# Other banks for group 0's second expert layers, reordered instructions in turns 0 to 2, masks and z copies ahead of centring and squares

## The edit

In turn 0 and 1, TensorE runs `r_products(0, 1)` behind the qs products of group 1 instead of ahead of them. The masks of group 1 come ahead of `centre_a(0)` on VectorE, the first two z copies ahead of `a_square(0)` on ScalarE; in the loop the fourth mask comes ahead of `centre_h`, and two z copies ahead of `h_square`. The second layers of group 0's experts 0 to 3 go to `ob` instead of `ring`, and its router to `om[0]` instead of `zb[1]`; the products, copies and waits of turn 1 are ordered anew around this. In the loop, `qs_copy(g + 1, 0)` of ScalarE closes a turn instead of opening the next, which is the same order.

```diff
-        ROUTER_BANKS = [(zb[1], zb[1])] + [(ring[0], ring[1])] * (G - 3) + [(tb, tb), (om[1], om[1])]
+        ROUTER_BANKS = [(om[0], om[0])] + [(ring[0], ring[1])] * (G - 3) + [(tb, tb), (om[1], om[1])]
...
         TURN_H2_BANKS = (ring, ring, zb)
+        FIRST_H2_BANKS = (ob, ob, zb)
...
 
             qs_copy(1, 0)
             qs_copy(1, 1)
-            a_square(0)
             z_copy(1, 0)
             z_copy(1, 1)
+            a_square(0)
             h_square(2)
             z_copy(1, 2)
             z_copy(1, 3)
...
             h_feat_copy(0)
             h1_relu(0, 0)
             h1_relu(0, 1)
+            a_square(1)
             rh_relu(0)
-            a_square(1)
+            h1_relu(0, 2)
             x_copy(4)
             s_feat_copy(2)
+            h2_relu(0, 2)
+            qs_copy(2, 0)
+            l_exp(0)
             h2_relu(0, 0)
-            h1_relu(0, 2)
-            h2_relu(0, 1)
-            l_exp(0)
-            h2_relu(0, 2)
 
             for g in range(2, G - 1):
                 k = g - 1
-                qs_copy(g, 0)
                 qs_copy(g, 1)
+                if g == 2:
+                    h2_relu(0, 1)
                 h_feat_copy(k)
                 h1_relu(k, 0)
                 h1_relu(k, 1)
-                h_square(g + 1)
                 z_copy(g, 0)
                 z_copy(g, 1)
+                h_square(g + 1)
                 z_copy(g, 2)
                 z_copy(g, 3)
                 h2_relu(k, 0)
...
                     x_copy(g + 3)
                 s_feat_copy(g + 1)
                 l_exp(k)
-
-
-            qs_copy(G - 1, 0)
+                qs_copy(g + 1, 0)
+
+
             qs_copy(G - 1, 1)
             h_feat_copy(G - 2)
             h1_relu(G - 2, 0)
...
             qs_copy(1, 0)
             qs_copy(1, 1)
             a_add(0)
-            centre_a(0)
             mask(1, 0)
             mask(1, 1)
+            mask(1, 2)
+            mask(1, 3)
+            centre_a(0)
             h_sums(2)
-            mask(1, 2)
             centre_h(2)
-            mask(1, 3)
             a_variance(0)
             h_variance(2)
             normalise_a(0)
...
             add_logits(0)
             centre_logits(0)
             a_variance(1)
+            qs_copy(2, 0)
             normalise_a(1)
-            qs_copy(2, 0)
 
             for g in range(2, G - 1):
                 k = g - 1
...
                 mask(g, 0)
                 mask(g, 1)
                 mask(g, 2)
+                mask(g, 3)
                 centre_h(g + 1)
-                mask(g, 3)
                 make_probs(k - 1)
                 compare(k - 1)
                 h_variance(g + 1)
...
                     if k == 0:
                         pe.wait_ge(x_copied, 2)
                     elif k >= 2:
-                        pe.wait_ge(h2_made[1], k - 1)
                         pe.wait_ge(l_added, k - 1)
+                        pe.wait_ge(h1_made[1] if k == 2 else h2_made[1], k - 1)
                 elif k >= 3:
                     pe.wait_ge(h2_weighted[2], k - 2)
                 for i in range(2):
...
                         pe.wait_ge(y_added, min(k + 2, G))
                         pe.wait_ge(x_copied, min(k + 3, G))
                         pe.wait_ge(a_ready, k)
+                        if k == 2:
+                            pe.wait_ge(h2_made[1], 1)
                         if k >= 3:
                             pe.wait_ge(o_added, k - 2)
                     else:
...
             def router_hidden(k):
                 pe.wait_ge(h_feat_made, k + 1)
                 if k == 0:
-                    pe.wait_ge(z_copied[1], 2)
+                    pe.wait_ge(z_copied[2], 2)
                 elif k < G - 2:
                     pe.wait_ge(h2_made[1], k + 1)
                 elif k == G - 2:
...
                 elif k < G - 2:
                     pe.wait_ge(z_copied[0], k + 2)
                     pe.wait_ge(z_copied[1], k + 2)
-                    if k == 0:
-                        pe.wait_ge(l_added, 1)
                 elif e == 1:
                     pe.wait_ge(y_added, G)
                     pe.wait_ge(o_added, k - 1)
...
 
             def h2_products(k, e):
                 pe.wait_ge(h1_made[e], k + 1)
-                if k < G - 2 and e == 0:
+                if k == 0 and e == 0:
+                    pe.wait_ge(a_ready, 2)
+                    pe.wait_ge(y_added, 4)
+                    pe.wait_ge(x_copied, 5)
+                elif k < G - 2 and e == 0:
                     pe.wait_ge(h1_made[1], k + 1)
                 elif k < G - 2:
                     pass
...
             z_products(0, 1)
             r_products(0, 0)
             s_transposes(1)
-            r_products(0, 1)
             x_transposes(3)
 
 
             qs_products(1, 0)
             qs_products(1, 1)
+            r_products(0, 1)
             omega_products(1, 0)
             omega_products(1, 1)
             z_products(1, 0)
...
             pe.wait_ge(rest_loaded, REST_LOADED)
             h1_products(0, 0)
             h1_products(0, 1)
+            h1_products(0, 2)
             router_hidden(0)
             x_transposes(4)
             s_transposes(2)
             router_logits(0)
+            h2_products(0, 2)
+            qs_products(2, 0)
             h2_products(0, 0)
             h2_products(0, 1)
-            h1_products(0, 2)
-            h2_products(0, 2)
-            qs_products(2, 0)
 
             for g in range(2, G - 1):
                 k = g - 1
```

More of the change, by code:

```diff
@@ L250, in h2_bank @@
         def h2_bank(k, e, side):
-            return (TURN_H2_BANKS if k < G - 2 else H2_BANKS if k < G - 1 else LAST_H2_BANKS)[e][side][:, layer_cols(k, e)]
+            return (FIRST_H2_BANKS if k == 0 else TURN_H2_BANKS if k < G - 2 else H2_BANKS if k < G - 1 else LAST_H2_BANKS)[e][side][:, layer_cols(k, e)]
         REST_LOADED = 16 * 16
```

## What the kernel has to compute

```python
# tokens: patches of 256 numbers, stride 8 rows
y = einsum('bpi,di->bpd', patches, W) + b
h = layernorm(y) * gamma + beta
# attention, 8 heads
s = layernorm(h)
qs = einsum('bti,hij->bhtj', s, Q)
Omega = einsum('bhtj,buj->bhtu', qs, s) * tril(ones)
es = einsum('hij,buj->bhui', E, s)
h = h + einsum('bhtu,bhui->bti', Omega, es)
# experts: top 2 of 6
f = layernorm(h)
p = softmax(relu(f @ router_w1 + b1) @ router_w2 + b2)
top_w, top_i = top_k(p, 2); routing = softmax(top_w)
h1 = relu(f @ w1[e] + b1[e]); h2 = relu(h1 @ w2[e] + b2[e]); o = h2 @ w3[e] + b3[e]
h = h + sum(o[top_i] * routing)
```

## Baseline

| what | value |
|---|---|
| time, median of 3 runs | 144.93 us (144.9 to 145.53) |
| profiled execution, its own time | 144.59 us |
| span of the profile | 142.8 us |
| TensorE (PE) busy | 128.9 us, 90% |
| VectorE (DVE) busy | 94.4 us, 66% |
| ScalarE (ACT) busy | 72.9 us, 51% |
| GpSimd (POOL) busy | 48.4 us, 34% |
| chain that ended last | PE 67%, DVE 12%, issue 10%, ACT 6%, POOL 3% |
| granted TensorE clock | 1.00 |

### One profiled run, no edit

The page is one execution under the profiler, slowest core; times in us unless marked ns, Lnnn a source line. Parts: engine busy times, 40 slices in busy tenths (PEclk is TensorE's granted clock), DMA queues, the critical chain, the costliest instruction groups (busy, mean ns, idle before and its releaser), DMA issues.

```text
span 142.8 us, 7110 instructions
## 1 busy us (share of the span) xinstructions
PE 128.9 (90%) x3014; PEld 106.4 (74%) x3014; DVE 94.4 (66%) x296; ACT 72.9 (51%) x209; POOL 48.4 (34%) x74
## 2 busy tenths in 40 slices
PE   5979889979969999999999999998998897999991
PEld 4768778757747778878876887697877785887890
DVE  0668366196438588768867775958695788776831
ACT  1322425435683964396429562775367536823720
POOL 7552805707172426242622354045504200020000
PEclk9999999999999999999999999999999999999999
DMA  4634122310000000120003000100010001000111
GB/s 79 135 78 81 10 53 63 76 34 7 0 7 0 5 0 5 33 57 0 5 18 68 5 5 5 27 5 5 5 26 5 5 2 30 5 0 5 30 30 28
DMA packets 12229, 3.69 MB, mean 26 GB/s; under 512 B 9190, under 2 KB 12198, under 8 KB 12198
## 3 DMA queue, kind: packets, MB, share of 16 engines
q1 hardware_dynamic: 12042, 3.15, 11.1%
q10 hardware_dynamic: 156, 0.10, 0.3%
HBM read 2.50 MB, written 0.74 MB: 23 GB/s over the span
## 4 chain that ended last, share of the span: by engine, by line
PE 67%; DVE 12%; issue 10%; ACT 6%; POOL 3%; DVEq 0%; ACTq 0%; POOLq 0%
PE banks L1132 10%; PE banks L1062 8%; PE banks L1289 8%; PE banks L1087 6%; PE banks L1219 5%; PE banks L1030 5%; DVE omega L719 5%; PE banks L1259 5%; PE banks L1115 4%; PE banks L984 4%; PE banks L1204 3%; POOL st L368 2%; ACT h L528 2%; PE banks L1279 2%; PE banks L1043 2%
## 5 line engine op out<-in xcount | busy, mean ns | idle before, releaser
L368 POOL TENSOR_TENSOR st<-st,minus_half 109x4 f32<-109x4 f32 x24 | 24.1, 1010 | 67.2 <-DVE st L656 67.2
L528 ACT ACTIVATE h<-banks,b_sb 128x180 f32<-128x180 f32 x48 | 16.8, 433 | 3.3 <-PE banks L1219 3.2
L1132 PE MATMUL banks<-e_t,z_t 128*64 128x65 f32 (+1 forms) x512 | 18.4, 222 | 0.0
L512 ACT ACTIVATE h<-banks,b_sb 128x360 f32<-128x360 f32 x24 | 12.5, 555 | 10.9 <-PE banks L1204 10.9
L1132 PEld LDWEIGHTS banks<-e_t,z_t 128*45 128x45 f32 (+1 forms) x512 | 16.4, 129 | 2.2 <-issue 2.0
L719 DVE TENSOR_TENSOR omega<-banks,causal 109x360 f32<-109x360 f32 x32 | 15.6, 526 | 3.6 <-PE banks L1087 3.6
L709 DVE COPY qs<-banks 128x360 f32<-128x360 f32 x16 | 8.5, 529 | 11.4 <-PE banks L1062 11.1
L1289 PE MATMUL banks<-w_w,h2w 64*64 64x64 f32 (+1 forms) x768 | 15.1, 218 | 0.1
L474 ACT COPY qs<-banks 128x360 f32<-128x360 f32 x16 | 7.4, 464 | 15.0 <-PE banks L1062 14.6
L1289 PEld LDWEIGHTS banks<-w_w,h2w 64*64 64x64 f32 (+1 forms) x768 | 14.1, 126 | 0.9 <-issue 0.3
L1115 PE MATMUL banks<-omega,s 45*64 45x180 f32 x256 | 13.6, 323 | 1.3 <-DVE omega L719 0.3
(11 more groups left out here) (113 smaller groups left out, 214.4 us busy)
## 6 DMA issues: line engine op xcount, KB each, us to landing
xin<-in_x_dram SPq DMA_DIRECT2D x16, 64.0 KB
out_dram<-hbuf SPq DMA_DIRECT2D x16, 45.0 KB, 1.7
w_w<-in_L_ffn_expert_w_dram SPq DMA_DIRECT2D x5, 96.0 KB, 2.5
xin<-in_x_dram SPq DMA_DIRECT2D x15, 28.0 KB
q_w<-in_L_attn_Q_dram SPq DMA_DIRECT2D x2, 128.0 KB, 2.9
e_raw<-in_L_attn_E_dram SPq DMA_DIRECT2D x1, 128.0 KB, 2.7
b_raw<-in_L_ffn_expert_b_dram SPq DMA_DIRECT2D x8, 1.5 KB
tokw_raw<-in_L_tok_W_dram ACTq DMA_DIRECT2D x1, 64.0 KB, 2.2
```

Of the source, the lines that this page charges most:

```text
L368: eng.tensor_tensor(st[0:ROWS, 1, :], st[0:ROWS, 0, :], minus_half[0:ROWS, :], ALU.pow).then_inc(done, 1)
L528: done = eng.activation(h2[k % 2][:, 2 * e + side, :], h2_bank(k, e, side), ACT.Relu, bias=b2_sb[:, 2 * e + side:2 * e + side + 1])
L1132: done = mm(yb[clip_rows(side), (D + 1) * p:(D + 1) * (p + 1)], z_t[:, i, :, :].rearrange("p c t -> p (c t)")[:, first:first + WIDTH[side] ...
```

## Forecast, written ahead of the run

The prediction took TensorE to bound the kernel and gave turns 0 to 2 a gain of 0.5 + 0.7 - 0.1 = 1.1 us, passed on to the end: 143.8 us, range 143.1 to 144.8.

## Timing with the edit

The kernel now needs 1.5% less time.

The changed kernel is faster: the ratio to the kernel before is 0.9851, 95% interval 0.9818 to 0.9883, which is 2.2 us of 144.93 us (1.7 to 2.6). The median of all its 8 runs is 143.52 us (142.63 to 145.37), beside 145.11 us for 8 runs of the kernel before. The ratio is taken without executions over 1.5% above the fastest of the same kernel, which were two of these eight (144.85 and 145.37 us); with them the medians differ by only 1.6 us.

The account below looks back on a forecast made before the run.

Parts of the forecast that it names:

- the two swaps in the loop: Loop: they move VectorE and ScalarE work that TensorE hardly waits for, so they were given no gain.
- The first wait: 0.70 us ahead of group 1's omega products: filled by r products; about 0.2 us opens for s_feat, net gain 0.5 us.
- The layer norm of group 0: Turn 1: centring behind four masks, ending near 34.3 us, makes TensorE wait 0.3 us at the h transposes; sum takes 0.1.
- the first gain: Net 0.5 us from filling the 0.70 us ahead of group 1's omega products; part of the layer norm wait comes from it.
- The list of three waits: TensorE stands still in turns 0 to 2 for 0.70, 0.98 and 0.35 us, 2.0 us in all.
- The second wait: 0.98 us ahead of group 0's last second layer: most goes through other banks and new order, 0.7 us in the sum.
- The wait that was to open for s_feat: Ahead of the qs products: they now wait for the s_feat copy behind more relus, about 0.3 us.
- The third wait: 0.35 us of TensorE ahead of group 2's omega products: it stays.
- The way to end slower: Later group 0 norm, omega's second half waiting for pair 1's relu, 1 us each: 145.8 us; slower by over 0.5%: 0.06.

Follow-up runs that it names:

- the part ahead of group 0's first layers: Against the kernel before, only r products behind group 1's qs products, masks ahead of centring, z copies ahead of the square in turn 1: ratio 0.9906, 1.4 us faster.
- the first trace of the change: First profiled execution of the whole change against the kernel before: 145.37 us, the longest of its eight runs.
- the second trace of the change: Second profiled execution of the same whole change: 143.10 us, beside 144.59 us profiled for the kernel before.

## Review

### Why the prediction was wrong

The forecast was 143.8 us, a gain of 1.1 us, with a range of 143.1 to 144.8. The kernel was 1.5% faster (2.2 us, 1.7 to 2.6), so 142.8 us from 144.93; measured again it was 1.3% faster (1.9 us), or 143.0 us. Direction and mechanism in turns 0 to 2 were right, with a gain put 0.4 us too small; a sum that gave the two swaps in the loop nothing was not.

**Main cause.** Most of the gain comes from turns 0 to 2: with the changes there and the loop as before, the kernel was 1.0% faster (1.5 us, 1.0 to 2.0), and the traces show TensorE at the h transposes of group 1 1.48 us earlier: waits of 0.70, 0.32 and 0.98 us are gone, and new ones of 0.18, 0.32, 0.15 and 0.19 us opened. What turns 0 to 2 leave, 0.4 to 0.7 us by the middle values, is put down to the loop, where the swaps of masks and z copies alone made the kernel 0.6% faster (0.3 to 0.9%). That they give this much on top of the rest is likely, not shown, as the intervals overlap.

**The two swaps in the loop, "I give them nothing": the step that failed.** It was read off a TensorE busy for 14.71 and 14.48 of 15 us. Those numbers do not show that it had nothing to wait for. Each of the five turns of the loop held a wait of 0.47 us of its weight loads for the fourth mask, inside a group of z products that stretched from 1.47 to 1.81 us. The view of that one line listed 3.2 us of idle time in 7 places for masks, five of them in the loop; with the whole change it lists none. The chain of waits of the kernel before showed it too, with the centring between two masks:

```profile
45.52 0.52 DVE omega L719
46.05 0.33 DVE h_c L659
46.38 0.45 DVE omega L719
46.83 0.04 issue
46.87 0.54 PE banks L1115 x8
```

The Trainium skill says in "Trainium Kernel Development and Optimization", section Performance Expectations, that matmul busy time is a bad metric for how close a kernel is to roofline, as matmuls are pipelined, and that the busy share of the weight loads is a good one. The trace agrees as far as it goes: of the same two windows of 15 us, where the products were busy 14.71 and 14.48, the weight loads were busy 12.37 and 11.96 us, and it is in their timeline that the wait stood.

**The mask without the z copies gains nothing.** With the mask alone moved, the z products took 1.47 us, but the z copies still stood 0.42 us behind the square of h on ScalarE, and TensorE waited 0.28 us for them, one group of products later. The four turns up to the gate transposes took 36.62 us in place of 36.54, and 35.40 with both swaps. Omega products, masks, z products, z copies and then a first layer are one chain here, and the centring and the square stood in it on two engines. The kernel even got 0.4% slower (0.1 to 0.7%); in its trace that time is lost behind the gate transposes, and why was not tested.

**Where part of the loop's gain went.** With the swaps alone turns 2 to 5 are 1.14 us shorter up to the gate transposes, but from there to the next h transposes they take 23.64 us in place of 22.79: waits of 0.40 us for the weighting of the second layers and 0.39 us put down to "issue" (the profile names nothing that ended them) were not there before. With the whole change they are 0.85 us shorter up to the gate transposes and 0.92 us longer behind them, so that its trace shows no shorter loop, 73.03 us in place of 72.96; that the loop pays in the whole rests on timed medians.

**The first wait: right.** The r products moved into the 0.70 us wait ahead of group 1's omega products were to give 0.5 us net of 0.2 us that opens ahead of the qs products. Those omega products start at 28.35 in place of 29.04 us, with 0.16 us of that due to an earlier head, so 0.53 us, and the new wait, for the copy of s_feat, is 0.18 us.

**The layer norm of group 0: right as a wait, too dear in the sum.** With four masks ahead of its centring it was to end near 34.3 us, with TensorE waiting 0.3 us for it at group 0's h transposes. TensorE waits 0.32 us and starts them at 34.18 us. The h transposes are still 0.64 us earlier than before (34.98 to 34.18, less 0.16), so the masks and z copies put first did not eat into the first gain, where the sum took 0.1 us off. The list of three waits had left out a fourth, 0.32 us of TensorE for a mask in group 1's z products: with the masks first it is gone, and the r products of group 1 start 3.46 us behind its omega products in place of 3.93.

**The second wait: too small.** The sum had 0.7 us for the wait of 0.98 us ahead of group 0's last second layer, behind a chain of logits and relus. With only the new banks and the new order from group 0's first layers on, the stretch between the h transposes of groups 0 and 1 went from 7.99 to 7.09 us, 0.9 us. With the whole change it is 7.15 us. The wait that was to open for s_feat ahead of the qs products was put at 0.3 us and is 0.19 us.

**The third wait, ahead of group 2's omega products, stays: right**, 0.35 us before and 0.37 after. **The way to end slower did not happen.** It had the norm of group 0 later still, and the second half of group 2's omega products stalled on the relu of pair 1; the norm cost 0.32 us, and the omega products run as one group of 1.44 us without a gap.

So turns 0 to 2 gave 1.48 us where 1.1 was forecast, which alone leads to 143.4 us and inside the range. By the middle values it is the loop that led out of it, and by little: 142.8 and 143.0 us stand beside a lower end of 143.1 (the medians of all runs of the change, 143.5 and 143.2 us, lie above it).

**What stays open.** The parts timed alone sum to more than the whole: 0.8 us (0.4 to 1.3) for the new banks and order, 1.4 us (0.9 to 1.8) for the part ahead of group 0's first layers and 0.9 us (0.4 to 1.3) for the swaps, beside 1.9 to 2.2 us; the intervals are wide enough for this to be spread alone. The part ahead of the first layers shows 0.6 us in its trace where 1.4 us was timed. The waits for "issue" in the same two groups of qs products, at about 71 and 87 us, were 0.36 and 0.22 us before, 1.01 and 0.77 us in the first trace of the change and 0.73 and 0.50 us in the second, so they differ from one execution of the same code to the next. That they grow because TensorE comes earlier does not fit: in the first trace it came later than before and waited longer, and with only the part ahead of the first layers it came earlier to the first of them and waited the same 0.36 us (at the second 0.77). What they wait for was not tested.

### What to carry to other kernels

A TensorE that is busy for 97% of a window could still wait in every turn here. Read the weight loads and the idle time by line before giving a stretch nothing, and look for a group of products that is longer in one place than the same count elsewhere (1.81 us against 1.47 for 32). When two chains share an engine, try the steps of the chain that TensorE waits for first on every engine of it at once; moving the mask alone only moved the wait here. And take one trace as one execution: waits of the same code differed by 0.3 us between two traces, and a gain seen in one stretch was gone by the end of the loop.

### What the runs showed of the hardware

- With the granted clock given as 1.00 throughout, one group of 32 qs products took 2.68 us in one execution of the changed kernel and 1.46 us in the seven other traces. One product of it took 504 ns in the median, 557 at most, in place of 312. The same products took 504 and 557 ns too where the trace of the change without the loop swaps gives a granted clock of 0.50. So TensorE most likely ran at the lower of its two levels (1.2 and 2.4 GHz) at the late head, though the profile's figure does not show it. The groups ahead of it were slow as well: four s transposes took 0.98 us, beside 0.58 in the second trace of the change. What kept the clock low was not tested.
- A drop of the granted clock to 0.50 for about 3 us (83 to 86 us, in one execution) made 16 qs products take 1.48 us in place of 0.84 and 64 products of third layers 1.93 us in place of 1.09.
- Waits that the profile puts down to "issue" fall on the same group of qs products near 71 us in all eight traces (0.32 to 1.05 us) and on another near 87 us in seven of them (0.22 to 0.78 us). In "Runtime: NRT & Kernel Launch", section Instruction fetch mechanics, the Trainium skill says that an engine's sequencer streams its instructions in blocks by its own DMA queue and that the cost of this is mostly hidden. Packets of instructions move near these waits, but none was shown to end one: in the trace of the kernel before, one packet moved between 69 and 70 us and one between 72 and 73 us, and none between 70 and 72 us, where the wait of 0.36 us ended at 71.82.
